# Attention loops written out, and the first batch's tiles split and moved group by group

## What was changed

- The loops over the batches become straight code for all 16 batches on all five engines.
- The first batch's q and k tiles get places of their own (`first_f`, `first_h`, `first_l`, in `probs`, which the first exponentials use only later). ScalarE makes the leading part, VectorE the rest; GpSimd has no part in it. They are projected in the order 0, 2, 1, 3.
- The stores and loads of the first batch go by head group: tiles 0 and 2 are stored first, groups 0 and 1 need them alone, groups 2 and 3 follow.
- The fills of `shift_row` for odd batches and the fill of `vx` move behind that; the counts of the waits are shifted by one batch, since the first batch no longer goes through `parts`.

Left out of the diff: the shifted counts and the moved lines of the mask's load and of the bias.

```diff
@@ -148,6 +148,9 @@
         max_p = sb("max_p", [GH * TT, 2, P], F32R)
         probs = sb("probs", [P, TT, GH, T])
         w_nat = probs[:, 0:3, 0, :].rearrange("p i (k c) -> p i k c", k=CT)
+        first_f = (qk_f[:, 0, :], qk_f[:, 1, :], probs[:, 0, 1, :], probs[:, 1, 1, :])
+        first_h = [probs[:, i, 2, :].bitcast(F32R) for i in range(4)]
+        first_l = [probs[:, i, 3, :].bitcast(F32R) for i in range(4)]
         av_s = sb("av_s", [P, NG, T])
         rsum = sb("rsum", [P, 2, NH])
         y_s = sb("y_s", [P, TT, C])
...
@@ -188,6 +191,10 @@
         split_step = sem("split_step")
         qk_split = sem("qk_split")
         parts_out = [sem("parts_out0"), sem("parts_out1")]
+        first_copied = sem("first_copied")
+        first_lead = sem("first_lead")
+        first_split = sem("first_split")
+        first_out = [sem(f"first_out{i}") for i in range(4)]
         qkx_in = [[sem(f"qkx_in{par}_{g}") for g in range(NG)] for par in range(2)]
         v_ready = sem("v_ready")
         v_copied = sem("v_copied")
...
@@ -236,13 +243,10 @@
 
             return ring[BANK["turn", kind, i]]
 
-        def bodies(eng, body):
-
-            body(0, 0, 0, True, False)
-            with eng.Fori(0, (NB - 2) // 2) as n:
-                body(2 * n + 1, n, 1, False, False)
-                body(2 * n + 2, n + 1, 0, False, False)
-            body(NB - 1, NB // 2 - 1, 1, False, True)
+        def bodies(body):
+
+            for batch in range(NB):
+                body(batch, batch // 2, batch % 2, batch == 0, batch == NB - 1)
 
         block = ctx.enter_context(nc.Block())
 
...
@@ -264,22 +268,30 @@
                     sp.dma_start(wf[:, c, :], w_gate_up.rearrange("(n c p) d -> n c p d", c=2, p=P)[batch, c]).then_inc(wf_in, 16)
                 sp.dma_start(wf[:, 2, :], w_proj.rearrange("(n r) (q d) -> n (r q) d", n=NB, d=T)[batch]).then_inc(wf_in, 16)
 
-            sp.wait_ge(fills, 1)
-            for par in range(2):
+            def load_shift(par):
                 for side, row in enumerate((ROW_BIAS, ROW_MAX)):
                     for odd in range(2):
                         sp.dma_start(qk[par][HALF * odd + row:HALF * odd + row + 2, side, :, :].bitcast(F32),
-                                     shift_row[:, :].unsqueeze(1).broadcast_to([2, HP, T])).then_inc(shift_in, 16)
+                                     shift_row[:, :].unsqueeze(1).broadcast_to([2, HP, T])).then_inc(shift_in[par], 16)
+
+            sp.wait_ge(fills, 1)
+            load_shift(0)
             sp.wait_ge(x_split, CT)
             load_x(1, 1)
 
             def store_parts(batch, par, i):
 
-                tile = 4 * batch + i
+                tile = 4 * batch + i - 4
                 wait(sp, qk_split, tile + 1, sp_passed)
                 for part in range(2):
                     sp.dma_start(parts_d[par, i // 2, HP * (i % 2):HP * (i % 2) + HP, DH * part:DH * part + DH, :],
                                  parts[:, i % 2, part, :].bitcast(F32)).then_inc(parts_out[i % 2], 16)
+
+            def store_first(i, n):
+                sp.wait_ge(first_split, n)
+                for part, src in enumerate((first_h[i], first_l[i])):
+                    sp.dma_start(parts_d[0, i // 2, HP * (i % 2):HP * (i % 2) + HP, DH * part:DH * part + DH, :],
+                                 src.bitcast(F32)).then_inc(first_out[i], 16)
 
             def load_side(par, side, g):
 
...
@@ -317,16 +329,27 @@
 
             sp.wait_ge(bias_step, 3)
             sp.dma_start(bias_d, bias_p[:, :, :].bitcast(F32)).then_inc(bias_stored, 16)
+            store_first(0, 1)
+            store_first(2, 2)
             sp.wait_ge(bias_stored, 16)
-            for g in range(NG):
-                load_bias(0, 0, g)
-            for side in range(2):
-                for i in range(2):
-                    store_parts(0, 0, 2 * side + i)
-                for i in range(2):
-                    sp.wait_ge(parts_out[i], 32 * side + 32)
-                for g in range(NG):
-                    load_side(0, side, g)
+            load_bias(0, 0, 0)
+            load_bias(0, 0, 1)
+            sp.wait_ge(first_out[0], 32)
+            load_side(0, 0, 0)
+            sp.wait_ge(first_out[2], 32)
+            load_side(0, 1, 0)
+            store_first(1, 3)
+            store_first(3, 4)
+            load_side(0, 0, 1)
+            load_side(0, 1, 1)
+            load_bias(0, 0, 2)
+            load_bias(0, 0, 3)
+            for i in (1, 3):
+                sp.wait_ge(first_out[i], 32)
+            for g in (2, 3):
+                load_side(0, 0, g)
+                load_side(0, 1, g)
+            load_shift(1)
             load_w(0)
 
             def body(batch, half, par, first, last):
...
@@ -368,13 +391,7 @@
                     sp.dma_start(wgu_d.rearrange("(n c p) d -> n c p d", c=2, p=P)[batch, c], wq2[:, c, :]).then_inc(w_out, 16)
                 sp.dma_start(wp_d.rearrange("(n r) (q d) -> n (r q) d", n=NB, d=T)[batch], wq2[:, 2, :]).then_inc(w_out, 16)
 
-            body(0, 0, 0, True, False)
-            with sp.Fori(0, (NB - 4) // 2) as n:
-                body(2 * n + 1, n, 1, False, False)
-                body(2 * n + 2, n + 1, 0, False, False)
-            body(NB - 3, NB // 2 - 2, 1, False, False)
-            body(NB - 2, NB // 2 - 1, 0, False, False)
-            body(NB - 1, NB // 2 - 1, 1, False, True)
+            bodies(body)
             load_max(4 * NB - 1, 1, NG - 1)
             sp.wait_ge(w_out, 16 * CHUNKS * NB)
             load_gate_up(2, 2 * FT - 2, 2 * FT)
...
@@ -433,8 +450,6 @@
                 pool.tensor_tensor(wq2[:, c, :], wb[:, c, :], wq1[:, c, :], ALU.add).then_inc(w_quant, 1)
 
             split_x(0)
-            for i in range(4):
-                split_qk(0, i)
 
             def body(batch, half, par, first, last):
                 group = 4 * batch
...
@@ -475,8 +492,14 @@
                     act.activation(vx[:, par, 2 * i + k, :, 0:DH],
                                    bank[:, C * k:C * k + C].rearrange("p (h d) -> p h d", d=DH), ACT.Copy).then_inc(v_copied, 1)
 
-            for i in range(2):
-                copy_q(0, i, ring[i])
+            for n, i in enumerate((0, 2, 1, 3)):
+                if i < 2:
+                    act.wait_ge(qk_ready, n + 1)
+                    act.activation(first_h[i], ring[i][:, :], ACT.Copy).then_inc(first_lead, 1)
+                    act.activation(first_f[i], ring[i][:, :], ACT.Copy).then_inc(first_copied, 1)
+                else:
+                    act.wait_ge(k_copied, n // 2 + 1)
+                    act.activation(first_h[i], first_f[i], ACT.Copy).then_inc(first_lead, 1)
             act.wait_ge(v_fill, 2)
             copy_v(0, 0, 0, ring[4])
             copy_v(0, 0, 1, ring[5])
...
@@ -570,13 +589,27 @@
 
             def copy_k(batch, half, par, i, bank):
                 wait(dve, qk_ready, 4 * batch + i + 1)
-                wait(dve, qk_split, 4 * batch + i - 1)
+                wait(dve, qk_split, 4 * batch + i - 5)
                 wait(dve, mask_in[par], 16 * half + 16)
                 dve.scalar_tensor_tensor(out=qk_f[:, i % 2, :], in0=bank[:, :], scalar=SCALE, in1=mask_b[:, par, :],
                                          op0=ALU.mult, op1=ALU.mult).then_inc(k_copied, 1)
 
-            copy_k(0, 0, 0, 2, ring[2])
-            copy_k(0, 0, 0, 3, ring[3])
+            def first_rest(n, i):
+                dve.wait_ge(first_lead, n + 1)
+                if i < 2:
+                    dve.wait_ge(first_copied, i + 1)
+                dve.tensor_tensor(first_l[i], first_f[i], first_h[i], ALU.subtract).then_inc(first_split, 1)
+
+            for n, i in ((1, 2), (3, 3)):
+                dve.wait_ge(qk_ready, n + 1)
+                dve.wait_ge(mask_in[0], 16)
+                dve.scalar_tensor_tensor(out=first_f[i], in0=ring[i][:, :], scalar=SCALE, in1=mask_b[:, 0, :],
+                                         op0=ALU.mult, op1=ALU.mult).then_inc(k_copied, 1)
+                first_rest(n - 1, i - 2)
+                first_rest(n, i)
+            dve.memset(vx[:, :, :, :, DH:2 * DH], 0.0).then_inc(v_fill, 1)
+            dve.wait_ge(v_fill, 1)
+            dve.memset(vx[:, :, :, :, DH:DH + 1], 1.0).then_inc(v_fill, 1)
 
             def max_bank(s, par, i, bank):
                 n = GH * TT * s + i
...
@@ -715,8 +748,8 @@
 
                 s = 4 * batch + st
                 if with_max:
-                    if first and st == 0:
-                        pe.wait_ge(shift_in, 128)
+                    if half == 0 and st == 0:
+                        pe.wait_ge(shift_in[par], 64)
                     wait(pe, qkx_in[par][st], 16 * LOADS * (half + 1))
 
                 def probs_times_v():
```

More of the change, by code:

```diff
@@ L172, in attention @@
         v_fill = sem("v_fill")
-        shift_in = sem("shift_in")
+        shift_in = [sem("shift_in0"), sem("shift_in1")]
         wt_ready = sem("wt_ready")
@@ L253, in _ @@
```

(36 more changed lines are left out.)

## What the kernel has to compute

```python
Q, K, V = (proj(Wq), proj(Wk), proj(Wv))             # x is [16, 256, 512], 16 heads of width 16
att = jnp.einsum('bhqd,bhkd->bhqk', Q, K) * (1.0 / math.sqrt(Dh))
att = att + b[0]
m = mask[:, None, None, :]
att = att * m + (1.0 - m) * NEG_INF
att = jax.nn.softmax(att, axis=-1)
y = jnp.einsum('bhqk,bhkd->bhqd', att, V)
...
wq_gu = ternary_quant(w_gate_up)                     # [4096, 512], groups of 64
gu = jnp.einsum('bsd,hd->bsh', y, wq_gu)
gate, up = jnp.split(gu, 2, axis=-1)
hn = rms_norm(silu(gate) * up)
out = x + jnp.einsum('bsh,dh->bsd', hn, ternary_quant(w_proj))
```

## Where the time went without the edit

| what | before |
|---|---|
| time, median of 3 runs (lowest, highest) | 1710.75 us (1708.57, 1721.86) |
| the profiled execution: its time, its span | 1721.61 us, 1719.8 us |
| mean granted TensorE clock | 0.96 |
| TensorE busy | 1623.0 us (94%) |
| VectorE, ScalarE, GpSimd busy | 999.6, 957.5, 671.2 us |
| instructions in the span | 30238 |

### Its profile

The page is one execution under the profiler, slowest core; times in us unless marked ns, Lnnn a source line. Parts: engine busy times, 40 slices in busy tenths (PEclk is TensorE's granted clock), DMA queues, the critical chain, the costliest instruction groups (busy, mean ns, idle before and its releaser), DMA issues. The chain is left out here.

```text
span 1719.8 us, 30238 instructions
## 1 busy us (share of the span) xinstructions
PE 1623.0 (94%) x8524; PEld 1012.4 (59%) x8524; DVE 999.6 (58%) x1709; ACT 957.5 (56%) x1869; POOL 671.2 (39%) x690
## 2 busy tenths in 40 slices
PE   3699999999999999999999799999999999999997
PEld 2344444444444444444443378888888888888885
DVE  1589978898789788987898242222222222323242
ACT  1177778678677777786777553333333333333332
POOL 3155534554455345543542123232323232323222
PEclk7599999999999999999998899999999999999999
DMA  4464446535554455454653220020202020201010
GB/s 134 126 161 126 130 131 166 140 108 153 150 140 140 121 150 160 119 145 126 154 125 120 72 92 25 1 74 1 74 0 73 0 73 0 73 0 49 1 49 25
DMA packets 108255, 159.34 MB, mean 93 GB/s; under 512 B 14576, under 2 KB 46064, under 8 KB 108176
## 3 DMA queue, kind: packets, MB, share of 16 engines
q1 hardware_dynamic: 108176, 158.49, 32.7%
HBM read 100.43 MB, written 56.69 MB: 91 GB/s over the span
## 5 line engine op out<-in xcount | busy, mean ns | idle before, releaser
L587 DVE TENSOR_REDUCE neg_max<-ring 128x1 f32<-128x512 f32 x1024 | 649.0, 683 | 163.1 <-PE ring L771 162.8
L494 ACT ACTIVATE probs<-ring 128x512 f32<-128x512 f32 x1024 | 561.0, 594 | 207.0 <-PE ring L744 180.9
L971 POOL TENSOR_TENSOR ssq<-ssq,sq 128x512 f32<-128x512 f32 x120 | 168.0, 1400 | 451.6 <-ACT sq L1019 451.6
L1047 DVE TENSOR_TENSOR h<-up_ps,silu 128x512 f32<-128x512 f32 x128 | 88.5, 692 | 412.6 <-PE up_ps L1116 341.7
L781 PE MATMUL av_ps<-probs,vx 128*32 128x512 f32 x2048 | 283.2, 626 | 0.2 <-ACT probs L494 0.2
L771 PE MATMUL ring<-qk_even 50*128 50x512 f32 x512 | 207.5, 480 | 37.9 <-DMA qk_even<-parts_d 30.9
L1017 ACT ACTIVATE hh<-h 128x512 fp32r<-128x512 f32 x128 | 80.9, 632 | 255.1 <-DVE h L1047 255.1
L771 PE MATMUL ring<-qk_odd 50*128 50x512 f32 x512 | 210.8, 471 | 3.3 <-ACT probs L494 0.7
L1116 PE MATMUL gate_ps<-yh,wgu 128*128 128x512 f32 x512 | 199.3, 389 | 1.2 <-POOL power L960 1.2
L1104 PE MATMUL out_ps<-wp,hh 128*128 128x512 f32 x512 | 200.1, 391 | 0.4 <-DVE hl L1051 0.4
L1104 PE MATMUL out_ps<-wp,hl 128*128 128x512 f32 x512 | 199.3, 389 | 0.0
(11 more groups left out here) (91 smaller groups left out, 2258.1 us busy)
## 6 DMA issues: line engine op xcount, KB each, us to landing
parts_d<-parts SPq DMA_DIRECT2D x128, 256.0 KB
qk_even<-parts_d SPq DMA_DIRECT2D x128, 128.0 KB
qk_odd<-parts_d SPq DMA_DIRECT2D x128, 128.0 KB
xs<-in_x_dram SPq DMA_DIRECT2D x16, 512.0 KB, 3.4
qk_even<-parts_d SPq DMA_DIRECT2D x128, 64.0 KB
wf<-in_L_ffn_w_gate_up_dram SPq DMA_DIRECT2D x32, 256.0 KB, 2.7
qk_odd<-parts_d SPq DMA_DIRECT2D x128, 64.0 KB
y_d<-y_s SPq DMA_DIRECT2D x16, 512.0 KB, 4.1
```

What stands on the lines that cost most here:

```text
L494: act.activation(probs[:, k, 2 * half + odd, :], bank[:, :], ACT.Exp).then_inc(exp_done, 1)
L587: dve.tensor_reduce(out=neg_max[:, par, c:c + 1], in_=bank[:, :], axis=AX.X, op=ALU.max, negate=True).then_inc(max_done, 1)
L971: pool.tensor_tensor(ssq[:, par, :], ssq[:, par, :], sq[:, f % 2, :], ALU.add).then_inc(ssq_done, 1)
L1047: dve.tensor_tensor(h[:, f % 2, :], up_ps[f % 2][:, :], silu[:, f % 2, :], ALU.mult).then_inc(h_done, 1)
```

## Measured

The edit saved 2.7% of the run time.

| what | before | changed |
|---|---|---|
| time, median (lowest, highest) of 4 runs on one chip | 1713.99 us (1708.57, 1721.86) | 1667.39 us (1664.53, 1672.36) |
| ratio, 95% interval | 1 | 0.9728 (0.9679 to 0.9776) |
| the profiled execution: time, span | 1721.61, 1719.8 us | 1667.16, 1665.3 us |
| mean granted TensorE clock | 0.96 | 0.976 |
| instructions in the span | 30238 | 25066 |

The account below looks back on a forecast made before the run. The prediction took TensorE to be held up in attention by the late start and by ScalarE's stops at six loop jumps: 1710.75 - 19 - 32 = 1660 us, between 1643 and 1685 us.

Parts of the forecast that it names:

- The loop term: Attention loop: writing out six jumps back, 6 us of TensorE each, removes 36 us together; 32 us counted.
- The start: Before the first score matmul: one trip for the first group alone brings it from 52.02 to about 33 us, 19 us less.
- that slack should hold: SyncE's queue at the start: second batch's later stores and loads wait behind the first batch's transfers, at no counted cost.
- The way to the slower side: 14 written-out batches: each fetch stop costs TensorE 6 us, 84 us replacing 36, about 1740 us; slower by over 1% 0.03.
- The reserve of 4 us: Loop part: 32 us counted of 36 us, since a longer program may leave short fetch stops elsewhere.

## Review

### Why the prediction was right in its total, and where a step of it missed

The prediction was 1660 us (1643 to 1685), with 19 us less for a shorter start and 32 us less for the jumps back of the loops; the kernel takes 1667.39 us, down from 1713.99 us. **The main cause is that ScalarE no longer jumps back at the end of a loop.** At each of the six jumps of the kernel before, ScalarE's next instruction came 3.4 to 4.9 us after the jump, 22.6 us of idle time in all. In each of these stops one transfer of 8192 B of kind "instruction" ran, and ScalarE went on 1.4 to 1.6 us after its end: it waited for its own instructions. With only ScalarE's loop written out, and the other engines' kept, the kernel was 28 us faster (1684.98 against 1713.31 us); with all of them, 38 us (1678.06 against 1716.2 us). The changed first batch brings the remaining 10.7 us (1678.06 to 1667.39 us; 10.3 us in the traces).

- **The loop term: 36 us counted from one jump, 32 us put in the sum.** It was read from one jump in the trace before: 42 matmuls fewer than an even pace of 28 per 4 us, at 7 per us, so 6 us each. The six batches with a jump became 34.45 us shorter in the traces, 5.7 us each; with ScalarE's loop alone written out 31.6 us, so some 3 of the 34 belong to the loops of the other engines. That term held. What made more of it than ScalarE's 22.6 us is TensorE's clock: TensorE itself stood for 16.3 us in the six stops, and behind each of them it ran 15 to 18 matmuls in a stretch of 4 us where 28 is the even pace, busy for all of it, at a clock of 0.50 to 0.57.
- **Not counted: the batches in the loop without a jump.** Each took 54.0 to 54.6 us and takes 53.4 to 53.5 us, 5.19 us over eight of them. With ScalarE's loop alone written out they stayed at 53.9 to 54.3 us and won only 1.1 us, so the rest of this part belongs to the other engines' loops. Which instructions it is was not isolated; in straight code, TensorE's sequencer has 18 fused register operations where it had 1089, and that they cost this time is my likeliest reading, not shown.
- **The start: 19 us counted; this is the step that failed.** It was said that the first matmul would come at about 33 us, and that SyncE's later transfers for the second batch would wait behind the first batch's but "that slack should hold". The first half was better than said: 29.65 us instead of 52.02 us, 22.4 us sooner, because the first tiles were stored from 15.32 us on and not from the 18.5 us that was counted. The slack did not hold. SyncE issued the last load of the feed-forward weights at 50.48 us; ScalarE's first weight cast waited for it until 54.72 us; the copy of the second batch's q tile came behind the cast, and TensorE, which needed its bank, stood for 11.31 us. With that load moved ahead of the last two groups' loads the wait was 3.06 us and the kernel 7.1 us faster (1660.26 us). The second batch therefore started 10.0 us sooner, not 19.
- **The way to the slower side, fetch stops in each batch of straight code, did not come.** No idle stretch of ScalarE ended on its own instructions in the whole loop part, and all 14 batches lie between 53.36 and 53.49 us, though from 217 to 895 us alone 33 transfers of instructions of 8192 B ran there. The reserve of 4 us held back for it was not needed.

So the total came out near partly by luck: the start's shortfall of 9 us was in the traces made good, but for 1.4 us, by the uncounted 5 us of the other batches and by the jumps, which brought 2.5 us more than the 32 put in. (By the medians the kernel is 46.6 us faster, by the two traces 54.5 us: the traced execution of before was 7.6 us above its median, and 5 of the 54.5 us, in the last batch and the feed-forward part, are no more than the spread between runs.)

**Why ScalarE and not the others.** All five engines jumped in a loop over the same batches, and four went on within 0.34 us, with no transfer of instructions in between. It isn't the traffic alone: in straight code the DMA share at that point was 1.01, with no stop. It isn't the engine: with 80 idle filler instructions ahead of VectorE's loop of 341, its jumps went from 0.3 us to 3.7 to 6.1 us, the transfers of instructions on DMA queue 14 from 31 to 60 over the stretch with the six jumps, and the kernel was 14 us slower in one run. It isn't only the place: ScalarE's loop of 397 stopped just as long with 100 and with 180 fillers ahead of it. So an engine stops at a jump where it waits for a transfer of instructions; that is shown. When a loop's start has to be fetched again is not: what fits all of it is a limit between 341 and 397 instructions at best, reached earlier when the loop lies badly, and that limit was not measured itself.

The Trainium skill, Runtime: NRT & Kernel Launch, section Instruction fetch mechanics, says that a taken branch whose target lies outside the held window forces a fetch of the target before the engine can go on, and holds larger windows on TensorE than on the others. By the first rule the stops of 3.4 to 4.9 us are such fetches, and by the second TensorE's 1581 instructions can jump in 0.3 us; the trace agrees with both, by the one transfer of instructions in each stop of ScalarE and by TensorE's jumps of 0.27 to 0.31 us. The section puts the window at two blocks of 256 instructions; by that, one of the three places tried for ScalarE's 397 should have fitted, and none did, so here the measurement decides: what could be used was less than that, if the recorded instructions are all there are.

### What to carry to other kernels

Look in the trace at each engine's first instruction after a loop's jump: an idle stretch that ends on "issue" is paid at every turn, and if the engine feeds TensorE, the fall of its clock adds to it (22.6 us of ScalarE's idleness went with 32 us of longer batches). The transfers of kind "instruction" in the trace's list of queues tell whether a loop is fetched again at each turn: here 31 on queue 14 over the stretch with the six jumps. Write out the loop of the engine that stops before writing out all: here ScalarE's alone brought 28 of 38 us; and, in a kernel like this one, count on a loop of some 340 instructions being near the edge, where even code added ahead of it can bring the stop.

When a start is made shorter, walk every in-order queue past the new start: what comes next in it was timed for the old one. Here one load issued at 50 us instead of 36 us in SyncE's queue held TensorE for 8 us more, of the 22 us that the faster first trip had won.

### What the runs showed that I had not expected

- Eighty instructions that do nothing useful, put ahead of a loop in an idle stretch of VectorE, cost 14 us in one run (1730.65 against 1716.2 us; the batches of the loop are 15 us longer in its trace), through six jumps of 3.7 to 6.1 us instead of 0.3 us.
- The length of a stop was set by how late its transfer of instructions started, 1.3 to 4.1 us after the jump, and not by the transfer itself, which took 0.3 to 0.8 us. Why it starts late was not tested.
- A stop of TensorE of 3.17 us at a jump was followed by a clock of 0.50, and it had come back to 1.00 within 9 us of TensorE's going on. With ScalarE's and VectorE's stops together, a stretch of 4 us had one matmul in it (222 to 226 us) and still a clock of 1.00, and the next a clock of 0.53: a stretch in which the engine stands can show the full clock, and the price comes behind it.

```profile
218.00:222.00 4.00, 4.00 (x27) 1.43 (x19) 2.26 (x4) 1.67 (x4) 3.83 (x5) 1.00 0.98 205
222.00:226.00 4.00, 0.08 (x1) 0.00 (x0) 0.13 (x1) 0.00 (x0) 0.00 (x0) 1.00 1.09 183
226.00:230.00 4.00, 3.38 (x14) 1.11 (x14) 2.35 (x4) 3.26 (x7) 0.72 (x2) 0.53 1.02 265
```
